# The last half column tile of a shared expert's down product: two 128-row matmuls in place of three 64-row ones

### What is the reference?

```python
x, xn = hidden_states, layernorm(hidden_states)   # (8, 512, 512), 4096 tokens
I, IS, H = 352, 704, 512                          # IS = 2 * I
# experts: y = sum over the token's 2 experts of weight * (silu(xn @ w_gate) * (xn @ w_up)) @ w_down
sh = silu(xn @ sw_gate) * (xn @ sw_up)            # (4096, 704)
y = y + sh @ sw_down                              # (4096, 704) @ (704, 512)
out = x + mixer(xn) * silu(y)
```

### What does the change do?

Features 64 to 127 of the sixth column tile do not exist, so partitions 0 to 63 of its operands lay unused. The hidden values' low part of this tile is now written there, in the tile that holds the high part on partitions 64 to 127. The same 64 rows of `sw_down` are loaded to both halves of the partitions and split in both. The product of the sixth tile is then two matmuls over 128 rows: (high and low) by the weights' high part, and (high and low) by the weights' low part. The second one also adds low by low, which the three products left out. The last piece of the weights' split is one operation of 128 x 3072 on each engine in place of one of 128 x 2560 and one of 64 x 512.

```diff
             if j == NJ:
-                return [w[:, SGU:SGU + SF * H], w[HALF:P, SGU + SF * H:WSH]]
+                return [w[:, SGU:WSH]]
...
-                e.dma_start(down[HALF:P, SF, :], sw_down[SF * P:, :]).then_inc(ws_loaded, 16)
+                for part in (slice(0, HALF), slice(HALF, P)):
+                    e.dma_start(down[part, SF, :], sw_down[SF * P:, :]).then_inc(ws_loaded, 16)
...
-                act.wait_ge(ws_loaded, 16 * 5)
+                act.wait_ge(ws_loaded, 16 * 6)
...
                     for lo, raw, hi in zip(ws_piece(ws[1], j), ws_piece(ws_raw, j), ws_piece(ws[0], j)):
-                        if lo.partition_size() != P:
-                            pool.wait_ge(ws_lo, NJ + 1)
                         ins = g.tensor_tensor(lo, raw, hi.bitcast(F32), ALU.subtract)
-                        if j == NJ:
-                            ins.then_inc(ws_lo, 1)
-                    if j < NJ:
-                        ins.then_inc(ws_lo, 1)
-                pool.wait_ge(ws_lo, NJ + 2)
+                    ins.then_inc(ws_lo, 1)
+                pool.wait_ge(ws_lo, NJ + 1)
...
                         if is_now(b, 0):
-                            pe.wait_ge(ws_lo, NJ + 2)
+                            pe.wait_ge(ws_lo, NJ + 1)
                     m = 0
                     for j in range(NJ):
-                        for a, c in PARTS:
-                            ins = t_.matmul(psM[:, t % 2, :], hidT[a][h_part(j), j, t * P:(t + 1) * P],
-                                            ws[c][h_part(j), SGU + j * H:SGU + (j + 1) * H],
-                                            start=(m == 0), stop=(m == 3 * NJ - 1))
+
+                        for a, c in PARTS if j < SF else ((0, 0), (0, 1)):
+                            ins = t_.matmul(psM[:, t % 2, :], hidT[a][:, j, t * P:(t + 1) * P],
+                                            ws[c][:, SGU + j * H:SGU + (j + 1) * H],
+                                            start=(m == 0), stop=(m == 3 * SF + 1))
                             m += 1
...
                     dve.wait_ge(hid_hi, b * NJ + j + 1)
-                    v.tensor_tensor(hidT[1][part, j, :], hid[part, j % 2, :],
-                                    hidT[0][part, j, :].bitcast(F32), ALU.subtract).then_inc(hid_lo, 1)
+                    to = hidT[1][:, j, :] if j < SF else hidT[0][0:HALF, j, :]
+                    v.tensor_tensor(to, hid[part, j % 2, :], hidT[0][part, j, :].bitcast(F32), ALU.subtract
+                                    ).then_inc(hid_lo, 1)
```

### What does the profiler show before the change?

The page is one execution under the profiler, slowest core; times in us unless marked ns, Lnnn a source line. Parts: engine busy times, 40 slices in busy tenths (PEclk is TensorE's granted clock), DMA queues, the critical chain, the costliest instruction groups (busy, mean ns, idle before and its releaser), DMA issues. The chain is left out here.

```text
span 1901.3 us, 30350 instructions
## 1 busy us (share of the span) xinstructions
PE 1815.4 (95%) x10198; PEld 1507.0 (79%) x10199; DVE 1041.5 (55%) x1756; ACT 810.4 (43%) x1524; POOL 577.7 (30%) x579
## 2 busy tenths in 40 slices
PE   4999999999999998999999998989999999998999
PEld 3877777777778786777777777989888988896887
DVE  5777777777776868843333333243333233325776
ACT  3656564747565666322222333333333333332332
POOL 1243443425161526300000201232333233327442
PEclk9999999999999999999999998999999999998999
DMA  7130303030302023514222223532333233327996
GB/s 223 67 129 4 132 9 123 11 121 14 118 22 110 33 99 136 200 56 167 102 109 110 99 70 124 185 107 72 112 120 109 83 117 128 112 71 257 350 339 220
DMA packets 99540, 226.82 MB, mean 119 GB/s; under 512 B 18865, under 2 KB 33201, under 8 KB 95409
## 3 DMA queue, kind: packets, MB, share of 16 engines
q1 hardware_dynamic: 79520, 189.04, 27.5%
q0 software_dynamic: 11360, 37.23, 6.3%
q10 hardware_dynamic: 8624, 0.10, 0.2%
HBM read 144.54 MB, written 81.79 MB: 119 GB/s over the span
## 5 line engine op out<-in xcount | busy, mean ns | idle before, releaser
L1571 PE MATMUL psG<-xsT_hi,we_hi 128*128 128x256 f32 (+1 forms) x888 | 250.6, 282 | 1.5 <-DVE xsT_lo L1691 1.5
L1571 PE MATMUL psG<-xsT_hi,we_lo 128*128 128x256 f32 (+1 forms) x888 | 250.7, 282 | 0.0
L1571 PE MATMUL psG<-xsT_lo,we_hi 128*128 128x256 f32 (+1 forms) x888 | 249.8, 281 | 0.0
L456 PE MATMUL psD<-xnT_hi,w_in_hi 128*128 128x512 f32 x576 | 227.2, 394 | 0.0
L456 PE MATMUL psD<-xnT_lo,w_in_hi 128*128 128x512 f32 x576 | 225.3, 391 | 0.0
L456 PE MATMUL psD<-xnT_hi,w_in_lo 128*128 128x512 f32 x576 | 225.3, 391 | 0.0
L372 POOL TENSOR_TENSOR seg_rhs_hi<-upto,dA_hi 128x1024 fp32r<-128x1024 f32 x64 | 135.9, 2145 | 242.9 <-DVE dA_lo L811 242.9
L1698 DVE TENSOR_TENSOR hid<-psG,gate 128x256 f32<-128x256 f32 (+1 forms) x111 | 46.2, 421 | 293.7 <-ACT gate L1637 293.7
L767 DVE SCALAR_TENSOR_TENSOR acc<-psD,cw,acc 128x511 f32<-128x511 f32 (+2 forms) x240 | 168.5, 744 | 28.9 <-ACT acc L624 25.3
L1571 PEld LDWEIGHTS psG<-xsT_hi,we_hi 128*128 128x128 f32 (+1 forms) x888 | 160.6, 181 | 3.6 <-issue 1.9
L1571 PEld LDWEIGHTS psG<-xsT_lo,we_hi 128*128 128x128 f32 (+1 forms) x888 | 160.7, 181 | 1.5
(11 more groups left out here) (241 smaller groups left out, 4276.6 us busy)
## 6 DMA issues: line engine op xcount, KB each, us to landing
expert_rows<-eo SPq DMA_DIRECT2D x74, 256.0 KB, 2.5
mixer_y<-ybuf SPq DMA_DIRECT2D x32, 512.0 KB, 2.6
s_y_in<-mixer_y SPq DMA_DIRECT2D x32, 512.0 KB, 3.3
y_raw<-mixer_y SPq DMA_DIRECT2D x32, 512.0 KB, 6.3
xrow<-_attn_hidden_states_dram SPq DMA_DIRECT2D x9, 1024.0 KB, 6.5
xn_rows<-xrow SPq DMA_DIRECT2D x8, 1024.0 KB, 4.8
xn_turned<-xnT_hi SPq DMA_DIRECT2D x8, 1024.0 KB, 8.4
xn_turned<-xnT_lo SPq DMA_DIRECT2D x8, 1024.0 KB, 10.3
```

The costliest lines, as they stand in the source:

```text
L456: ins = t.matmul(dst, w[s][:, k, j * P:(j + 1) * P], xnT[m][:, k, :], start=(n == 0), stop=(n == 3 * KH - 1))
L1571: ins = t.matmul(psG[0:rows, j, g, 0:PAIR], we[slot][a][:, c0:c0 + rows], xsT[c][:, k, :], start=(m == 0), stop=(m == 3 * KH - 1))
```

### What were the times without the change?

| what | value |
| --- | --- |
| time, median of 3 runs | 1901.79 us (1900.76 to 1902.65) |
| the profiled execution's own time | 1903.16 us |
| its span in the trace | 1901.3 us |
| TensorE (PE) busy, share of the span | 1815.4 us, 95% |
| VectorE (DVE) / ScalarE (ACT) / GpSimd (POOL) busy | 1041.5 / 810.4 / 577.7 us |
| mean granted TensorE clock | 0.985 of full speed |
| first and last start of a shared down matmul | 804.1 and 1171.9 us |

### What was predicted before the run?

The prediction took TensorE to bound the steady part of the shared stage. It summed 7.3 us for removed matmuls and 14.1 us for closed row-count gaps to 21.4 us, forecasting 1880.5 us, range 1877.5 to 1888.0 us.

### What happened to the run time?

Faster: a run takes 0.95% less time than it did.

| | before | after |
| --- | --- | --- |
| time, median of 6 runs | 1902.22 us (1900.76 to 1906.34) | 1885.16 us (1880.42 to 1887.54) |
| ratio, with 95% interval | | 0.9905 (0.9889 to 0.9920) |
| profiled execution, its span | 1903.16 us, 1901.3 us | 1883.18 us, 1881.1 us |
| mean granted clock of the profiled execution | 0.985 | 0.985 |
| shared stage, first gate_up to first expert matmul | 419.8 us | 396.3 us |

The interval of the ratio is a gain of 15.2 to 21.1 us. Between the two profiled executions, which have the same mean clock, it is 20.2 us: 1.4 us ahead of the shared stage, 23.6 us in it, and 4.8 us lost behind it.

What follows compares the result with a forecast made beforehand.

Steps and rivals of the forecast that it cites:

- What bounds the stage: Steady part of the shared stage: TensorE, busy all 50.00 us of the window, sets the pace, so work removed saves time.
- One matmul fewer per token tile: Shared down product: one matmul of 18 goes in each of 32 token tiles, at 0.227 us each, 7.3 us.
- The changes of row count: Shared down product: gaps where 128 rows turn to 64 and back close, 32 x 0.44 = 14.1 us.
- What lies off the path: Around the shared stage: extra 128 KB weight load, write to other partitions and merged split operation add nothing to the path.
- only the 7.3 us come: Rival, shared down product: gaps belong to the tile's order, not its row count; 1894.5 us; no separate chance given.
- the denser stream is granted the lower clock for longer: Strongest way to end slower: over 21 us given back, about 1907 us; chance of slower by over 0.2% is 0.02.

### Why was the prediction right?

The prediction forecast 1880.5 us, a gain of 21.4 us, and the kernel took 1885.16 us, 17.1 us less between the medians (15.2 to 21.1 us by the interval). The mechanism and both of its terms were right; the total was somewhat too high, mostly by the clock, to which it gave no term.

**What bounds the stage.** The prediction said that in the shared stage TensorE alone sets the pace, so that its saved time comes through. It did: in the profiled executions the stage went from 419.8 to 396.3 us, while no wait of TensorE in it grew by more than 0.1 us. Of these 23.6 us about 21 are the change; the rest is a lower granted clock of the kernel before in that execution (0.96 and not 1.00 from 780 to 860 us, by an estimate 0.04 x 80 = 3.2 us, a part of it in idle time).

**One matmul fewer per token tile: forecast 7.3 us.** Right. With 18 matmuls of 128 rows a token tile took 4.08 us, with 17 it took 3.86. The medians of the whole kernels, 1888.0 us with three full-row matmuls in the sixth column tile and 1885.16 us with two, are only 2.8 us apart, but their runs differ in the clock. At one mean clock they say the same as the trace: at 0.986 three runs with three matmuls took 1887.53 to 1888.00 us and the one with two took 1880.42 us, at 0.983 one of each took 1893.92 and 1887.54 us, so 6.4 to 7.6 us.

**The changes of row count: forecast 14.1 us, two per token tile at 0.22 us.** This is the main cause of the gain, and it was named rightly. With all matmuls at 128 rows, but as many as before, the kernel took 1888.0 us, 13.6 us less (13.0 us less at one mean clock). With the gaps left in and one 64-row matmul taken out it took 1896.73 us, only 4.9 us less. With half of the changes of row count and the same work it took 1896.17 us, 5.4 us less, where 7 us were forecast for it. With three times as many, 192 and not 64, it took 1932.0 us, 30.4 us more, or 26 to 28 us more at one mean clock, where 128 x 0.22 = 28 us were forecast for it. At such a change the next weights were not loaded under the matmul that runs: their load began 0.31 us after that matmul's start and not together with it, and the first matmul behind it took 0.50 us in the records, not 0.39. The 0.50 alone is no sign of a change of row count: the first down matmul of a sequence, behind eight matmuls of 2 columns, shows 0.49 us in both kernels. The late load is what marks it. The Trainium skill, TensorEngine Tiling (Array Packing), Key Properties, says "Mode switching requires drain", and its list of configurations puts 64 rows and 128 rows in different modes; by that rule the traces agree, at 0.21 to 0.22 us for each switch of this kernel. That the engine itself took these matmuls for another mode is inferred from that agreement and not shown.

**The sum.** Over one sequence, from the first down matmul to the second gate_up matmul behind them, the trace has 928.94 - 910.52 = 18.42 us before and 917.63 - 901.84 = 15.79 us after. That is 2.63 us, 21.0 us for eight sequences, against 21.4 forecast. The sequence's first matmul, before and then after:

```profile
910.52 0.49 PE L1162 MATMUL s_psM<-ws_hi,s_hidT_hi 128*128 128x512 f32 x1
```

```profile
901.84 0.49 PE L1159 MATMUL s_psM<-ws_hi,s_hidT_hi 128*128 128x512 f32 x1
```

**What lies off the path.** The extra weight load of 128 KB, the write to other partitions and the merged split operation were put at nothing. The kernel that has them all and still 18 matmuls per tile fell by 13.0 us at one mean clock, where the closed gaps alone were put at 14.1 us. So together they cost about 1 us, if anything; these runs can't settle it, as the interval of that kernel's gain is 8.2 to 16.7 us.

**The rivals.** That only the 7.3 us come, since the gaps belong to the order of the tile, did not hold: three full-row matmuls in the same place had no gap. That the denser stream is granted the lower clock for longer and gives over 21 us back did not hold in its size. But something of it may be there: 1885.16 us is 4.7 us above the 1880.5 forecast, inside the range. The six runs of the changed kernel follow their mean granted clock: 1880.42 us at 0.986, 1883.18 us at 0.985, 1884.65 to 1886.08 us at 0.984, 1887.54 us at 0.983. The forecast took all of the stage's gain as the kernel's and put the clock at nothing. In the profiled execution the routed experts, whose code did not change, took 541.1 us and not 536.4, with TensorE at a mean clock of 0.97 and not 0.98. One place shows most of it. These are windows around the same group of matmuls, of the changed kernel and then of the kernel before (the column behind POOL's is the granted clock):

```profile
1629.10:1635.90 6.80, 6.19 (x15) 4.90 (x16) 2.93 (x6) 2.48 (x6) 3.81 (x7) 0.50 0.78 247
```

```profile
1652.00:1659.00 7.00, 6.06 (x34) 5.25 (x35) 3.10 (x7) 3.42 (x8) 4.15 (x7) 1.00 0.70 238
```

And the first two matmuls of that group in the two timelines, again the changed kernel first (start, duration, and at the end the wait ahead):

```profile
1629.71 0.80 PE L1582 MATMUL psO<-we_hi,hidT_hi 128*128 128x512 f32 x1 [2.62 <-DVE hidT_lo L1702]
1630.30 0.63 PE L1582 MATMUL psO<-we_lo,hidT_hi 128*128 128x512 f32 x1
```

```profile
1652.94 0.50 PE L1584 MATMUL psO<-we_hi,hidT_hi 128*128 128x512 f32 x1 [2.64 <-DVE hidT_lo L1704]
1653.27 0.39 PE L1584 MATMUL psO<-we_lo,hidT_hi 128*128 128x512 f32 x1
```

In both, TensorE had waited 2.6 us for VectorE. In one the granted clock behind the wait was 0.50 (1.2 GHz) for 6.8 us, in the other 1.00 (2.4 GHz). By an estimate from these rows, 6.8 us at half clock give back 3.4 us, most of the 4.7 us that this stage lost. Such stretches come without the change too: in the shared stage it was the kernel before that had more of them. Whether the change makes them more likely over many runs is open. The kernel before spans 0.983 (1906.64 us) to 0.987 (1898.75 us) in 21 runs, the changed kernel 0.983 to 0.986 in six. Compared at one mean clock, the changed kernel is 20.3 us faster at 0.986, 19.6 at 0.985, 19.5 at 0.984 and 19.0 at 0.983. So 1 to 2 us of the forecast 21.4 did not come at any clock, for a reason that stays open, and the rest of the miss goes with the clock of the runs.

### What carries over to other kernels?

Read a TensorE stream from start to start, not by busy time: both kernels show it as busy for all of a 50 us window, and yet 0.44 us of each 4.52 us token tile was lost in gaps that stand in the records as a late weight load and idle time put to "issue". A remainder tile of 64 rows among 128-row tiles cost these 0.44 us on top of its matmuls. Fill it up to the full row count with useful terms, or at least put such tiles side by side, which brought 5.4 us here for a change of order alone. And before a difference of a few us between two kernels is put down to a change, look at the mean granted clock of the runs: from 0.983 to 0.986 the same kernel differed by 6 to 7 us.

### What was not expected of the hardware?

Not every smaller row count pays. The routed experts' down product of the kernel before goes from 128 rows to 96 and back, and its timeline has no gap:

```profile
1205.28 0.19 PEld L1584 LDWEIGHTS psO<-we_hi,hidT_hi 96*128 96x128 f32 x1
1205.50 0.40 PE L1584 MATMUL psO<-we_hi,hidT_hi 96*128 96x512 f32 x1
...
1205.97 0.39 PE L1584 MATMUL psO<-we_hi,hidT_lo 96*128 96x512 f32 x1
1205.97 0.19 PEld L1571 LDWEIGHTS psG<-xsT_hi,we_hi 128*128 128x128 f32 x1
1206.20 0.28 PE L1571 MATMUL psG<-xsT_hi,we_hi 128*128 128x256 f32 x1
```

The steps are 0.23 us, and the loads start with the matmul ahead; in the whole span no idle time ahead of this product is put to "issue". So in this kernel the 64-row matmuls pay for the change and the 96-row ones don't. That the number of rows makes the difference is likely but not shown: the 64 rows lie on partitions 64 to 127 and the 96 rows on 0 to 95, and no run has 64 rows on partitions 0 to 63. A 64-row matmul between others of its kind (in the kernel that put the 64-row groups side by side) took 0.23 us for 512 columns, the same as one of 128 rows: half of the rows save nothing. The Trainium skill, TensorE: Matmul & The Clock Gate, in its table "Why this matters for your kernels", says that a single matmul with 32 rows takes the time of one with 128; no run here has 32 rows, for 64 the trace agrees with 0.23 us for both.
